# The target part of a gated graph layer as two half-precision parts under a scale found on the chip

### What does this kernel compute?

```python
z = jnp.concatenate([x[dst], x[src], edge_attr], axis=-1)
gate = jax.nn.sigmoid(z @ W_f + b_f)
core = jax.nn.softplus(z @ W_s + b_s)
agg = jax.ops.segment_sum(gate * core, dst, num_segments=x.shape[0])
x = _layernorm(x + (x + agg))
```

### Which lines change?

The largest absolute weights and bias of the target part are reduced over the partitions, and with the 128 features they bound the target part. From the bound's exponent bits a power of two is made, with its inverse. The projection now writes the scaled target part as an fp16 value and an fp16 remainder (`node_parts`). The one-hots are turned by an ordinary matmul with the identity times the scale, and copied out as bf16; the window product is two matmuls of bf16 one-hots with the two fp16 parts.

```diff
 # gate stage
-        into_t = mem.acc[:, 4 * STEPS:5 * STEPS, D:2 * D]
+        into_t = sb("into_t", [P, STEPS, P], BF16)
...
-                            last = nc.tensor.transpose(into_t_ps[q % 2][:, i, :], into[:, u, :], mem.ident[:])
+                            last = nc.tensor.matmul(into_t_ps[q % 2][:, i, :], into[:, u, :], mem.ident_scaled[:],
+                                                    start=True, stop=True)
...
-                            last = nc.tensor.matmul(z_ps[q % 2][:, i, 0:2 * D], into_t[:, u, :],
-                                                    window(mem.nodes[:, :, 0:2 * D], w[u]), start=False, stop=True)
+                            for e in range(2):
+                                last = nc.tensor.matmul(z_ps[q % 2][:, i, 0:2 * D], into_t[:, u, :],
+                                                        window(mem.node_parts[:, :, e, :], w[u]), start=False,
+                                                        stop=(e == 1))
 # end of the third layer
+                nc.vector.tensor_reduce(largest[:, 0:1], mem.w3[:, 0, :], AX.X, ALU.max, apply_absolute_value=True)
+                nc.vector.tensor_reduce(largest[:, 1:2], mem.b3[:], AX.X, ALU.max,
+                                        apply_absolute_value=True).then_inc(largest_made, 1)
...
+                nc.vector.scalar_tensor_tensor(bound[:, 0:1], bound[:, 0:1], float(D), bound[:, 1:2],
+                                               ALU.mult, ALU.add).then_inc(bounded, 1)
...
+                nc.vector.tensor_scalar(bound[:, 0:1], bound[:, 0:1], 1.0 / NODE_TOP, 1.0,
+                                        ALU.mult, ALU.max).then_inc(bounded, 1)
...
+                nc.vector.tensor_scalar(power_i, bound_i, EXPONENT, None, ALU.bitwise_and).then_inc(bounded, 1)
...
+                nc.vector.reciprocal(mem.node_scale[:, 1:2], mem.node_scale[:, 0:1])
+                nc.vector.tensor_scalar(mem.ident_scaled[:], mem.ident[:], mem.node_scale[:, 0:1], None,
+                                        ALU.mult).then_inc(bounded, 1)
...
+                pool.partition_all_reduce(bound[:], largest[:], P, REDUCE_MAX).then_inc(bounded, 1)
 # projection of the fourth layer
+        def fine_part(dve, w):
+            dve.wait_ge(coarse, w + 1)
+            return nc.vector.scalar_tensor_tensor(mem.node_parts[:, w, 1, :], whole[:, w % 2, :], inverse,
+                                                  mem.node_parts[:, w, 0, :], ALU.mult,
+                                                  ALU.subtract).then_inc(fine, 1)
...
         def split(dve, w, sums):
-            nc.vector.tensor_tensor(window(mem.nodes[:, :, 0:2 * D], w), sums[:, 0:2 * D], mem.b3[:], ALU.add)
-            return nc.vector.tensor_copy(window(mem.acc[:, :, 0:2 * D], w), sums[:, 2 * D:4 * D])
+            if w >= 2:
+                dve.wait_ge(fine, w - 1)
+            nc.vector.tensor_tensor(whole[:, w % 2, :], sums[:, 0:2 * D], mem.b3[:], ALU.add).then_inc(joined, 1)
+            if w:
+                fine_part(dve, w - 1)
+            last = nc.vector.tensor_copy(mem.acc[:, w, 0:2 * D], sums[:, 2 * D:4 * D])
+            dve.wait_ge(joined, w + 1)
+            nc.vector.tensor_scalar(mem.node_parts[:, w, 0, :], whole[:, w % 2, :], inverse, None,
+                                    ALU.mult).then_inc(coarse, 1)
+            return last
```

More of the change, by code:

```diff
@@ L52 @@
 SLOPE = 0.2
+NODE_TOP = 16384.0
+EXPONENT = 0x7F800000
 SOFT_RANGE = 60.0
@@ L104, in __init__ @@
         self.b3 = sb("b3", [P, 2 * D])
+        self.node_scale = sb("node_scale", [P, 2])
+        self.ident_scaled = sb("ident_scaled", [P, P])
         self.step_rows = nc.dram_tensor("step_rows", [GROUPS_MAX, ROW], I32).ap()
@@ L1572, in layer2 @@
         norm = sb("norm", [P, 2])
+        largest = sb("largest", [P, 2])
+        bound = sb("bound", [P, 2])
+        (largest_made, bounded) = sems(nc, ctx, "l2_largest_made", "l2_bounded")
         link, tanh_made, squared, total_made, reduced, root_made = sems(
@@ L1594, in layer2 @@
         tanhs, squares = mem.nodes[:, 0:WINDOWS, 0:D], mem.acc[:, :, 0:D]
+        bound_i, power_i = bound[:, 0:1].bitcast(I32), mem.node_scale[:, 0:1].bitcast(I32)
         with nc.Block() as block:
@@ L1618, in _ @@
                 dve.wait_ge(link, 6)
+                dve.wait_ge(bounded, 1)
+                nc.vector.scalar_tensor_tensor(bound[:, 0:1], bound[:, 0:1], float(D), bound[:, 1:2],
+                                               ALU.mult, ALU.add).then_inc(bounded, 1)
+                dve.wait_ge(bounded, 2)
+                nc.vector.tensor_scalar(bound[:, 0:1], bound[:, 0:1], 1.0 / NODE_TOP, 1.0,
+                                        ALU.mult, ALU.max).then_inc(bounded, 1)
+                dve.wait_ge(bounded, 3)
+                nc.vector.tensor_scalar(power_i, bound_i, EXPONENT, None, ALU.bitwise_and).then_inc(bounded, 1)
+                dve.wait_ge(bounded, 4)
+                nc.vector.reciprocal(mem.node_scale[:, 1:2], mem.node_scale[:, 0:1])
+                nc.vector.tensor_scalar(mem.ident_scaled[:], mem.ident[:], mem.node_scale[:, 0:1], None,
+                                        ALU.mult).then_inc(bounded, 1)
+                dve.wait_ge(bounded, 5)
             @block.gpsimd
             def _(pool):
+                pool.wait_ge(largest_made, 1)
+                pool.partition_all_reduce(bound[:], largest[:], P, REDUCE_MAX).then_inc(bounded, 1)
                 pool.wait_ge(total_made, 1)
@@ L1634, in layer3 @@
     with ExitStack() as ctx:
-        mem.hold(ctx, "l3", nodes=True, acc=True)
-        link, negated, stored = sems(nc, ctx, "l3_link", "l3_negated", "l3_stored")
-        def split(dve, w, sums):
-            nc.vector.tensor_tensor(window(mem.nodes[:, :, 0:2 * D], w), sums[:, 0:2 * D], mem.b3[:], ALU.add)
-            return nc.vector.tensor_copy(window(mem.acc[:, :, 0:2 * D], w), sums[:, 2 * D:4 * D])
+        mem.hold(ctx, "l3", acc=True)
+        mem.node_parts = ctx.enter_context(nc.sbuf_tensor("l3_node_parts", [P, WINDOWS, 2, 2 * D], F16))
+        whole = ctx.enter_context(nc.sbuf_tensor("l3_whole", [P, 2, 2 * D], F32))
+        link, negated, stored, joined, coarse, fine = sems(nc, ctx, *(
+            "l3_" + n for n in ("link", "negated", "stored", "joined", "coarse", "fine")))
+        inverse = mem.node_scale[:, 1:2]
+        def fine_part(dve, w):
[3 more added lines that the diff above has]
+                                                  ALU.subtract).then_inc(fine, 1)
+        def split(dve, w, sums):
+            if w >= 2:
[8 more added lines that the diff above has]
+            return last
         def negate_gate(dve):
@@ L1654, in _ @@
                 sp.wait_ge(stored, 16)
+            @block.vector
+            def _(dve):
+                fine_part(dve, WINDOWS - 1)
+                dve.wait_ge(fine, WINDOWS)
         phase_gate(nc, mem, a["edge_attr"])
```

### Where does the old version spend its time?

How to read it: one execution, slowest core, us unless ns; L and a number is a source line. 1 busy time by engine, 2 the same in 40 slices (tenths; PEclk the granted TensorE clock), 3 DMA queues, 4 the chain that set the end, 5 groups by cost and what they waited for, 6 DMA issues and landing times. The chain is left out here.

```text
span 4808.2 us, 88266 instructions
## 1 busy us (share of the span) xinstructions
PE 3407.8 (71%) x30194; PEld 2893.5 (60%) x30195; DVE 2569.1 (53%) x5513; ACT 1648.5 (34%) x3736; POOL 1795.2 (37%) x1756
## 2 busy tenths in 40 slices
PE   0011004888878259999999647983699999999995
PEld 0011003877867248888888546873377777777774
DVE  3078997656655570000000160115588888888888
ACT  0001001344434154000000020003288888888885
POOL 1037777777760000000000000000266666666663
PEclk9955557999999679999999878996899999999998
DMA  9944333333323323333333227981244444444444
GB/s 350 430 162 164 122 120 101 125 116 120 125 84 125 87 85 92 129 113 112 112 112 119 88 69 242 318 266 28 92 134 134 135 133 134 135 134 133 135 135 100
DMA packets 359293, 679.60 MB, mean 141 GB/s; under 512 B 68901, under 2 KB 270927, under 8 KB 344319
## 3 DMA queue, kind: packets, MB, share of 16 engines
q1 hardware_dynamic: 260190, 323.01, 21.8%
q10 hardware_dynamic: 27394, 234.37, 12.7%
q0 software_dynamic: 71456, 118.57, 9.4%
HBM read 536.86 MB, written 138.88 MB: 141 GB/s over the span
## 5 line engine op out<-in xcount | busy, mean ns | idle before, releaser
L908 PE MATMUL s1n_sums_ps<-weigh_pieces,s1n_blocks 128*128 128x258 bf16 x8550 | 972.9, 276 | 138.7 <-DVEq L1494 129.9
L1282 POOL DMA_INDIRECT s_rows<-b_rows,step_src x888 | 893.0, 1006 | 410.1 <-issue 236.8
L908 PEld LDWEIGHTS s1n_sums_ps<-weigh_pieces,s1n_blocks 128*128 128x128 bf16 x8550 | 839.2, 98 | 272.2 <-DVEq L1494 132.3
L699 POOL DMA_INDIRECT blocks<-b_value,b_place x831 | 849.5, 1022 | 271.2 <-issue 250.9
L759 PE MATMUL b_sums_ps<-m_pieces,b_turned 128*128 128x128 bf16 x8550 | 491.3, 220 | 364.6 <-DVE x_one L688 364.6
L759 PEld LDWEIGHTS b_sums_ps<-m_pieces,b_turned 128*128 128x128 bf16 x8550 | 484.3, 98 | 364.7 <-issue 364.7
L732 ACT ACTIVATE b_turned<-b_turned_ps 128x1024 bf16<-128x1024 bf16 x399 | 336.4, 954 | 982.5 <-PE b_turned_ps L746 781.7
L688 DVE TENSOR_TENSOR x_one<-x_one,b_sums_ps 128x512 f32<-128x512 f32 (+1 forms) x741 | 478.0, 668 | 330.9 <-PE b_sums_ps L759 330.8
L431 ACT ACTIVATE xt<-p_turned 128x128 f32<-128x128 f32 (+2 forms) x200 | 71.2, 357 | 1393.3 <-PE p_turned L406 1391.4
L1397 PE MATMUL s_z_ps<-l_nodes,l_acc 128*128 x1776 | 500.9, 405 | 38.0
L1382 PE MATMUL s_z_ps<-w,s_edge 128*128 128x256 f32 x1776 | 468.8, 387 | 73.7 <-issue 41.4
(11 more groups left out here) (217 smaller groups left out, 4053.1 us busy)
## 6 DMA issues: line engine op xcount, KB each, us to landing
blocks<-zeros ACTq DMA_DIRECT2D x57, 1600.0 KB, 38.9
b_blocks<-blocks ACTq DMA_DIRECT2D x57, 1600.0 KB
s1n_blocks<-blocks SPq DMA_DIRECT2D x114, 800.0 KB, 6.0
s_edge<-edge_attr SPq DMA_DIRECT2D x888, 64.0 KB, 2.2
b_keys<-key_rows SPq DMA_DIRECT2D x104, 512.0 KB, 3.8
s_blocks<-blocks SPq DMA_DIRECT2D x57, 800.0 KB, 6.3
s_blocks<-blocks ACTq DMA_DIRECT2D x57, 800.0 KB, 8.2
s_rows<-b_rows,step_src POOLq DMA_INDIRECT x888, 2.9
```

The source lines that it names most:

```text
L699: pool.indirect_dma_start(flat, bass.IndirectOffsetOnAxis(ap=place[:, t:t + 1], axis=0), value[:, t:t + 1], None).then_inc(placed[b % 4], 16)
L908: last = nc.tensor.matmul(sums_ps[j % SUM_SLOTS][:], blocks[:, j % BLOCK_SLOTS, k, :], pieces[:, k, e, :], start=(k == 0 and e == 0), stop ...
L1282: pool.indirect_dma_start(rows[:, u, :], None, mem.b_rows, bass.IndirectOffsetOnAxis(ap=mem.step_src[:, STEPS * g + u:STEPS * g + u + 1], ...
```

### How long did it take before?

| what | value |
|---|---|
| median of 3 runs | 4822.44 us (4819.18 to 4822.81) |
| span of the profiled execution | 4808.2 us |
| TensorE matmul (PE) busy | 3407.8 us, 71% |
| VectorE (DVE) busy | 2569.1 us, 53% |
| ScalarE (ACT) busy | 1648.5 us, 34% |
| GpSimd (POOL) busy | 1795.2 us, 37% |
| 4100 to 4500 us, in the gate stage | PE 375.65, DVE 342.11, ACT 330.44, POOL 275.08 us busy, granted TensorE clock 1.00 |

### Did it help?

Run time went up by 0.56%.

The changed kernel took 4849.51 us (median of 4 runs, 4845.35 to 4852.79) beside 4820.81 us for the kernel before in the same comparison (4 runs): a ratio of 1.0056, 95% interval 1.0042 to 1.007, or 28.7 us slower. The forecast was 4808 us.

A forecast was written before the change was run, and what follows sets the result against it. VectorE was taken to bound the gate stage at 11.45 us per group. A gate gain of 28 us less 13 us for projection and scale made 15 us faster, 4808 us, range 4792 to 4828.

The forecast's parts named there:

- VectorE sets the pace of the gate stage, and TensorE holds it up for about 0.26 us per group: Gate stage: four batches of 2.44 us, 1.60 us register reload and 0.09 us drain make VectorE's 11.45 of 11.71 us.
- TensorE saves 0.30 us per batch, enough that it stops delaying VectorE: Gate stage: window product falls from 500.9 to about 200 us, turn grows by 170 us; net 131 us less on TensorE.
- The gate stage was to give 28 us: Gate stage: 0.26 us less in each of 111 groups; the rest of TensorE's relief becomes idle time.
- The projection costs 11 us: Last layer's projection: two more VectorE operations make the split set the pace, 0.34 us for each of some 33 windows.
- Finding the scale costs 1 to 2 us: Small added operations that find the scale: 1 to 2 us more.
- The strongest way to the other side: Gate stage stays at 11.71 us per group, waiting for ScalarE's copy; split over 0.6 us per window; 4846 us; slower: chance 0.13.

### Why was the prediction wrong?

The main cause: the changed kernel is 28.7 us slower because the projection pays 14 us for the split into two parts and the gate stage, which was to pay it back twofold, gains nothing. Its chain on TensorE is as long as before, since the second pass of the turn, which delays a copy on ScalarE that TensorE waits for, and a dearer restart at each group head use up what the half-precision product saves. In the traces the projection grew by 13.8 us, the gate stage by 7.5 and the stretches around them by 3.1; where the other 4.3 us of the 28.7 lie stays open. With the turn alone put back to one pass, the gate stage fell from 1311.1 to 1271.6 us and the kernel became faster than before, 4795.2 against 4811.9 us; with the projection's added work alone in the kernel before, the time rose by 14.0 us.

- "VectorE sets the pace of the gate stage, and TensorE holds it up for about 0.26 us per group": the floor was right, the pacing engine was not. VectorE's own pace was put at 11.45 us per group, and two runs that shortened TensorE's chain, one with fixed window numbers on TensorE and one with the one-pass turn, came out at 11.43. But TensorE's chain is the longer of the two: with VectorE's register load taken out of the changed kernel altogether, a group still took 11.83 us. VectorE's idle time between groups was its own reload, but it also hid a wait: with the reload gone, VectorE stood there 1.22 us for TensorE's sums. For the kernel before this is read from its trace alone; no run took VectorE's load out of it.
- "TensorE saves 0.30 us per batch, enough that it stops delaying VectorE": this is the step that failed. It was worked out by halving and doubling busy times, and left out that the window product waits for ScalarE's copy, which the second pass of the turn delays. Start to start, a batch fell only from 2.77 to 2.62 us: the window product gave back 0.47 us, the turn took 0.22, and the edge product behind the shorter product started the turn 0.10 us later. At the group head the step from the window product to the next edge product did not shrink but grew, from 1.52 to 1.73 us. In the kernel before, most of that restart lay behind the 0.96 us of the fp32 product; the half-precision one takes 0.49 us and leaves it open. Three batches saved about 0.45 us and the head gave it back, so a group went from 11.72 to 11.79 us. Without TensorE's register load and address arithmetic the group was 11.43 us; moving the load alone shortened the head to 1.00 us. The growth of the head lies ahead of the loop's end, which TensorE's instruction stream reaches 0.41 us behind the start of the last window product and not 0.17 us; the work from there to the next edge product is 1.33 us before and after.
- The gate stage was to give 28 us and cost 7.5: 36 of the 43 us between the forecast and the measured change.
- "The projection costs 11 us": right in mechanism, too small. The added 0.30 us per window was near the 0.34 expected, but it was counted for 33 windows only, on the assumption that TensorE is slower in the first third of the projection. In the kernel before only the first two windows were slower (1.92 and 1.64 us, then 0.97 to 1.07). It cost 14 us.
- "Finding the scale costs 1 to 2 us": about right. The stretch from the third layer's projection to the fourth's grew by 2.8 us in the profiled execution, but by 1.1 to 1.7 us in four other kernels with the same operations. The small operations ahead of the norm added 1.25 us in all five; the rest differs from run to run.
- The strongest way to the other side was named as a gate stage that stays where it was, with 4846 us, because TensorE still waits for ScalarE's copy of the turned one-hots. That wait is there: the window product begins 0.14 us after the copy ends, in every batch from 3700 to 4700 us before and after, and the gate stage did not become faster. That the time came near 4846 us is luck: the split was to cost over 0.6 us per window and cost 0.30, and the gate stage, which was to stay, became 7.5 us longer.

TensorE's busy time was no measure of the pace: from 3700 to 4700 us it fell from 938.83 to 868.13 us, and a group took no less time (11.72 us before, 11.78 on average after).

### What carries over to other kernels?

When an engine looks relieved on paper, add up its steps start to start over one whole turn of the loop, the head of the loop included, and not the busy times of its groups: here the shorter product uncovered the instruction work that had run behind it (from the window product to the next edge product over a group head 1.73 us, not 1.52), and the pass added ahead of a copy that TensorE waits for cost its full length (0.22 us per batch). Where two engines are within 3% of each other, the gain ends at the other one's pace (here 11.43 against 11.72 us, at most 32 us of 4820), so price every side cost, such as preparing the operand in another form, against that bound. And an exact half-precision operand is not free on the other side of the product: the scale cost a second pass of the turn, which alone was worth 40 us here.

### What did the runs show of the hardware that was not expected?

In the changed kernel TensorE's restart at the head of a group of four batches, with one load of eight registers, takes 1.73 us from the start of the last window product to the next edge product. It takes 0.56 us with the load and the address arithmetic left out (TensorE with fixed window numbers); moving only the load away (TensorE's load behind the first sums product) took 0.73 us off. The load itself stands in the changed kernel's trace from 3700 to 4700 us with 0.587 to 0.604 us, median 0.592, in 85 groups. VectorE's load of 24 registers stands there with 1.599 to 1.619 us, median 1.603.

Two engines that loaded registers at the same time did not disturb each other visibly. The two loads overlap in all 85 of these groups. TensorE's took 0.59 us there and, with VectorE's left out, 0.590 us (84 groups); VectorE's took 1.60 us there and, with TensorE's left out, 1.602 us (88 groups).
